# Output projection: two output chunks at a time, their matmuls alternating between two PSUM banks

**Profile.** How to read it: one execution, slowest core, us unless ns; L and a number is a source line. 1 busy time by engine, 2 the same in 40 slices (tenths; PEclk the granted TensorE clock), 3 DMA queues, 4 the chain that set the end, 5 groups by cost and what they waited for, 6 DMA issues and landing times.

```text
span 2256.4 us, 18655 instructions; the slowest of 8 cores (2243.1 to 2256.4 us)
## 1 busy us (share of the span) xinstructions
PE 1657.9 (73%) x5016; PEld 505.6 (22%) x5016; DVE 405.6 (18%) x731; ACT 454.9 (20%) x773; POOL 85.2 (4%) x117
## 2 busy tenths in 40 slices
PE   3877778887777764777734877739999838999962
PEld 1311111111221221222210111113334303333320
DVE  0000000000010104333320133232220124222014
ACT  0111153335100003444430111201110031111021
POOL 1000000000000000000000000000001100000100
PEclk9855555555555555555555555559999958999975
DMA  4201101000000000000032110052445932361821
GB/s 73 39 10 11 13 5 10 10 10 5 6 9 10 5 1 0 1 1 1 0 85 27 37 38 0 1 75 38 75 66 85 141 83 63 50 103 18 132 47 74
DMA packets 75992, 82.18 MB, mean 36 GB/s; under 512 B 28032, under 2 KB 53120, under 8 KB 75904
## 3 DMA queue, kind: packets, MB, share of 16 engines
q0 software_dynamic: 65424, 62.95, 19.0%
q1 hardware_dynamic: 10480, 18.05, 2.3%
HBM read 135.55 MB, written 8.39 MB: 64 GB/s over the span
## 4 chain that ended last, share of the span: by engine, by line
PE 69%; issue 13%; DVE 7%; DMA 7%; ACT 3%; DVEq 0%; ACTq 0%; POOL 0%; POOLq 0%; SPq 0%
PE pb L151 69%; DMA wd<-wdT 2%; DMA wproj_sb<-wprojT 2%; DVE z_sb L151 2%; DVE z L151 1%; DVE x1full_sb L151 1%; DVE stt_sb L151 1%; ACT a_sb L151 1%; DVE outh_sb L151 1%; DMA wu<-wuT 1%; ACT klat_sb L151 1%; ACT stt_sb L151 0%; DVE wka_sb L151 0%; DVE vlat_sb L151 0%; ACT kfm L151 0%
## 5 line engine op out<-in xcount | busy, mean ns | idle before, releaser
L151 PE MATMUL pb<-xb,wq 128*128 128x512 bf16 (+1 forms) x960 | 465.5, 497 | 126.9 <-PE pb L151 2.8
L151 PE MATMUL pb<-x1full_sb,wg 128*128 128x512 bf16 x768 | 292.4, 381 | 24.1 <-DMA wg<-wgT 24.1
L151 PE MATMUL pb<-x1full_sb,wu 128*128 128x512 bf16 x768 | 292.3, 381 | 9.3 <-DMA wu<-wuT 6.6
L151 PE MATMUL pb<-attn_sb,wproj_sb 128*128 128x512 bf16 x256 | 145.3, 589 | 87.4 <-DMA wproj_sb<-wprojT 48.9
L151 PEld LDWEIGHTS pb<-xb,wq 128*128 128x128 bf16 x960 | 100.3, 105 | 486.1 <-issue 482.2
L151 PE MATMUL pb<-a_sb,wd 128*128 128x512 bf16 x768 | 171.1, 379 | 13.5 <-DVE z_sb L151 5.0
L151 ACT ACTIVATE gsil<-pb 128x512 bf16<-128x512 f32 x96 | 57.4, 598 | 331.1 <-PE pb L151 331.1
L151 DVE TENSOR_SCALAR ub<-pb 128x512 bf16<-128x512 f32 x96 | 66.4, 691 | 292.7 <-PE pb L151 292.7
L151 PEld LDWEIGHTS pb<-x1full_sb,wg 128*128 128x128 bf16 x768 | 73.5, 96 | 179.4 <-issue 171.8
L151 PE MATMUL pb<-P,vlat_sb 128*64 128x122 bf16 (+1 forms) x272 | 77.5, 285 | 31.7 <-DVE P L151 2.6
L151 PEld LDWEIGHTS pb<-a_sb,wd 128*128 128x128 bf16 x768 | 73.5, 97 | 110.8 <-issue 27.8
(11 more groups left out here) (70 smaller groups left out, 1037.6 us busy)
## 6 DMA issues: line engine op xcount, KB each, us to landing
wd<-wdT POOLq DMA_DIRECT2D x48, 512.0 KB, 6.4
wg<-wgT POOLq DMA_DIRECT2D x12, 1024.0 KB, 10.1
wu<-wuT POOLq DMA_DIRECT2D x12, 1024.0 KB, 14.6
xres<-xT SPq DMA_DIRECT2D x4, 2048.0 KB, 11.3
y<-outh_sb SPq DMA_DIRECT2D x4, 2048.0 KB, 6.9
wq<-wqkv_r POOLq DMA_DIRECT2D x24, 256.0 KB, 4.5
xb<-xT POOLq DMA_DIRECT2D x8, 513.5 KB, 20.7
wproj_sb<-wprojT POOLq DMA_DIRECT2D x8, 256.0 KB, 4.3
```

The lines of the kernel that those rows point to most:

```text
L151: inst = getattr(engobj, o.name)(*o.args, **o.kw)
```

**Old kernel.**

| | before |
|---|---|
| time, median of 3 runs | 2260.11 us (2259.24 to 2264.05) |
| profiled execution, its own time | 2258.3 us |
| span of its slowest core (cores 2243.1 to 2256.4) | 2256.4 us |
| mean granted TensorE clock, all cores | 0.649 to 0.652 of full speed |
| TensorE busy | 1657.9 us, 73% of the span, 5016 matmuls |
| VectorE, ScalarE busy | 405.6 us, 454.9 us |
| matmuls of the projection (256) | 145.3 us busy, mean 589 ns, from 1209.0 to 1432.9 us |
| idle time of TensorE before them | 87.4 us, of it 48.9 for the weights' DMA |

**Computes.**

```python
x = L0_attn_x
x = _layernorm(x + attn(x), axis=-1)     # attn ends in: out @ W_proj.T + b_proj
x = _layernorm(x + ffn(x), axis=-1)      # ffn: (silu(x @ wg.T) * (x @ wu.T)) @ wd.T
```

**Change tried.** In `s3_proj` the loop over eight output chunks becomes one over four pairs. For every contraction chunk `kc` there are now two matmuls in a row, one into bank 0 for chunk `2*fp` and one into bank 1 for chunk `2*fp+1`. Both evictions and both bf16 copies of a pair come behind its sixteen matmuls. The instructions, their number and operands are the same; only their order, and with it the waits that `Sched` derives, differ.

```diff
-            for fc in range(8):
-                bank = (r * 8 + fc) % 2
+            for fp in range(4):
                 for kc in range(8):
-                    S.op("T", "matmul",
-                         (pb[bank][:, 0:512],
-                          wproj_sb[:, 1024 * kc + 128 * fc:1024 * kc + 128 * (fc + 1)],
-                          attn_sb[:, TOK * kc + 512 * r:TOK * kc + 512 * (r + 1)]),
-                         dict(start=(kc == 0), stop=(kc == 7), skip_group_check=True),
-                         reads=("wproj", "attn"), writes=(PB[bank],))
-                S.op("V", "scalar_tensor_tensor",
-                     (z_sb[sl][:, 512 * fc:512 * (fc + 1)], pb[bank][:, 0:512],
-                      c_bproj[:, fc:fc + 1], xres_sb[sl][:, 512 * fc:512 * (fc + 1)],
-                      ALU.add, ALU.add),
-                     reads=(PB[bank], "consts", f"xres{sl}"), writes=(f"z{sl}",))
-                S.op("S", "activation",
-                     (zb_sb[sl][:, 512 * fc:512 * (fc + 1)],
-                      z_sb[sl][:, 512 * fc:512 * (fc + 1)], AF.Copy),
-                     reads=(f"z{sl}",), writes=(f"zb{sl}",))
+                    for bank, fc in ((0, 2 * fp), (1, 2 * fp + 1)):
+                        S.op("T", "matmul",
+                             (pb[bank][:, 0:512],
+                              wproj_sb[:, 1024 * kc + 128 * fc:1024 * kc + 128 * (fc + 1)],
+                              attn_sb[:, TOK * kc + 512 * r:TOK * kc + 512 * (r + 1)]),
+                             dict(start=(kc == 0), stop=(kc == 7), skip_group_check=True),
+                             reads=("wproj", "attn"), writes=(PB[bank],))
+                for bank, fc in ((0, 2 * fp), (1, 2 * fp + 1)):
+                    S.op("V", "scalar_tensor_tensor",
+                         (z_sb[sl][:, 512 * fc:512 * (fc + 1)], pb[bank][:, 0:512],
+                          c_bproj[:, fc:fc + 1], xres_sb[sl][:, 512 * fc:512 * (fc + 1)],
+                          ALU.add, ALU.add),
+                         reads=(PB[bank], "consts", f"xres{sl}"), writes=(f"z{sl}",))
+                    S.op("S", "activation",
+                         (zb_sb[sl][:, 512 * fc:512 * (fc + 1)],
+                          z_sb[sl][:, 512 * fc:512 * (fc + 1)], AF.Copy),
+                         reads=(f"z{sl}",), writes=(f"zb{sl}",))
```

**Estimate beforehand.** The prediction took TensorE's projection matmuls, each waiting for the one before, as the bound. About 38 us over blocks 0 and 1 and 12 each over 2 and 3, less some pairs, made about 58 saved: 2202 us, between 2182 and 2230.

**Outcome.** The edit saved 2.9% of the run time.

| | before | after |
|---|---|---|
| time, median | 2260.28 us (10 runs) | 2193.61 us (9 runs) |
| ratio after / before | | 0.9707, 95% interval 0.969 to 0.9723 |
| profiled span, slowest core | 2256.4 us (core 7) | 2190.2 us (core 3) |
| matmuls of the projection, busy, mean | 145.3 us, 589 ns | 84.9 us, 462 ns |
| TensorE's waits for VectorE's evictions in the projection | 5.0 us, 2 times | 42.4 us, 26 times |

A forecast was written before the change was run, and what follows sets the result against it.

The forecast's parts named there:

- What bounded the projection: Projection matmuls on TensorE: each waits for the one before in its bank, one per 0.733 us instead of 0.43, half clock.
- The clock: TensorE in the projection: dense pairs raise it, most pairs after the first at 2.4 GHz, near 6.4 us each.
- blocks 2 and 3: Projection of token blocks 2 and 3: 7 us saved each at the half clock, about 12 each with the clock raised.
- The price: Projection evictions on VectorE: overlap with matmuls lost, two tiles 1.72 us apart, the second waiting for the first's copy.
- The prediction's rival: Clock stays half; uncovered evictions with LayerNorm's tail cost over 4.2 us a pair; at 5 us, 2273 us; slower: chance 0.02.
- The first pair of blocks 2 and 3: Start of these blocks' projection: VectorE still normalises for 12 us, so this pair gains nothing and loses 1.6 us.
- Blocks 0 and 1: Projection of token blocks 0 and 1: 19 us saved at the half clock, about 38 with the clock raised.

**Why the prediction was right.**

**What bounded the projection.** The prediction said that each matmul waited, by semaphore, for the one directly ahead of it, since both write one PSUM bank, and that this made 0.733 us of what is 0.43 at the half clock. This is the main cause of the outcome, and it is shown from both sides. With the old order kept and that wait alone left out, the kernel took 2149.2 us against 2258.1, the projection's matmuls of blocks 0 and 1 running without a gap. With the new, bank-alternating order and the wait put back, it took 2281.1, 1.0% slower than before. Alternating banks does nothing by itself; it moves the awaited matmul from one place back to two. The Trainium skill, TensorE: Matmul & The Clock Gate, section "Step-by-step: what each phase is for", says that the drain of one matmul overlaps the filling of the next in a stream, and that a matmul standing alone can't hide it. This case agrees: 0.58 us for one alone plus 0.15 for the semaphore, against 0.43 from start to start in a stream, all at 1.2 GHz.

**The clock.** The prediction said that a pair's sixteen packed matmuls would raise the clock from the half to the full level, and that it would survive the waits between pairs. It did: the projection began at 1204.0 us, the clock was 0.50 until 1207 and 1.00 from 1209 on; a pair then took 6.53 us where 6.4 were forecast. It was lost and regained at 1225 and again at 1253, and after the long waits for VectorE in blocks 2 and 3, where pairs took 7.8 to 9.3 us. That the clock matters this much was tested by raising it for the old order with 16 extra matmuls ahead of three of the blocks: 2215.0 us against 2258.1, though every old wait was kept. With the alternating order and the old wait the clock stayed at 0.50, so it is the closer packing that raises it in the changed kernel. The Trainium skill, same page, section "What's actually happening", says that the throttled clock is the default and that activity releases it; the two levels and the rise under packed matmuls in this trace agree.

**The price.** The prediction said that with both banks filled together the evictions are no longer hidden, and that the second waits for ScalarE's copy of the first. TensorE's waits for VectorE in the projection went from 5.0 to 42.4 us, of which 15.9 are for its normalising at the start of blocks 2 and 3; the evictions start 1.71 us apart (1.72 forecast). That it is ScalarE's copy is what the trace after says (0.96 us idle until `zb`); the row that the prediction read it from, in the kernel before, puts the wait down to a matmul. At the half clock the price by itself is 22.9 us, or 1.8 for most pairs, as the run of the new order with the old wait put back shows. The prediction's rival, the clock left at half and evictions that cost more than the 4.2 us that packing saves a pair, did not come about: the clock rose, and 1.8 is less than 4.2. How long a pair of the changed kernel takes with the clock left at half, 9.1 us by the forecast, no run shows.

**The first pair of blocks 2 and 3.** The prediction said that it gains nothing and loses 1.6 us, since VectorE is still normalising. From the start of block 2 until both banks are free again took 1292.17 - 1276.65 = 15.5 us; before, the third group started 13.8 us after the block did (1318.64 to 1332.45). That is 1.7 lost.

**The terms, and the one that was missing.** Blocks 0 and 1 gained 34.6 us (about 38 forecast), blocks 2 and 3 gained 11.3 and 10.6 (about 12 each). They add up to 56.5; the forecast took 58 for the whole. The sum missed a term: the LayerNorm's own sums on TensorE start while the clock is still full, and the three LayerNorms that follow a projection took 2.3, 2.5 and 2.7 us less, 7.5 together. The forecast of 2202 was 8 us above the measured 2193.6, and this term is of that size; the other terms were 1.5 us too high together. With it 64 us are accounted for on the slowest cores of the two traces. The 2 to 3 us that are left have to do with which core is compared: the projection took 162.6 us from first to last matmul on the slowest core after, which lost the clock twice in blocks 0 and 1, and 158.4 in the mean of the eight, and the mean span fell by 68.1.

**What to carry to other kernels.**

When a scheduler guards a tile by its last writer, look at how far back on the same engine the awaited instruction stands: a chain of accumulating matmuls that wait for each other pays its whole latency each time (a matmul every 0.73 instead of 0.43 us here at the half clock, 0.525 instead of 0.216 at the full one). Dropping the needless wait gave 109 us here, changing the order so that it reaches two back gave 67 and uncovered two evictions a pair. A change that packs TensorE's stream is to be priced at both levels of the clock, and the gain then reaches the stretch behind it as well.

**What was not expected of the hardware.**

A wait that reaches two matmuls back is free at the half clock, but not at the full one. At the half clock a matmul starts every 0.43 us in the changed kernel, and also in the old order without any wait of TensorE on itself. At the full clock it is every 0.262 us with the waits and every 0.216 without. Gate and up, which the change doesn't touch, show the same pattern in the timeline of the kernel after, 0.22 and 0.31 us in turn:

```profile
1443.36 0.38 PE L151 MATMUL pb<-x1full_sb,wg 128*128 128x512 bf16 x1
1443.58 0.38 PE L151 MATMUL pb<-x1full_sb,wu 128*128 128x512 bf16 x1
1443.89 0.38 PE L151 MATMUL pb<-x1full_sb,wg 128*128 128x512 bf16 x1
```

The going from bank to bank isn't what costs it. The last product of the feed-forward part goes through eight banks in turn, so that the earlier matmul on the same bank is eight places back and no wait on it is made. In the kernel before it runs like this:

```profile
1756.78 13.52 PE L151 MATMUL pb<-a_sb,wd 128*128 128x512 bf16 x61 [0.42 <-DVE z_sb L151]
```

Single starts in this row are 0.216 us apart. An estimate for gate and up: from 1560 to 1680 us in the kernel before, on its slowest core, 467 of their matmuls start 0.257 us apart in the mean, 0.041 above 0.216; for 1536 matmuls that is some 60 us. It was not tried whether they can be had.

Also, the old pattern, with a matmul every 0.49 us, held the full clock for 59 us in blocks 0 and 1 (1212 to 1271) once 16 packed matmuls had raised it, but in the kernel before, with one every 0.70 us, it stayed at the half clock through the whole projection. The level of a stretch depended on what came ahead of it as well as on its own pace.
